# A macaron block on eight cores: one more group by squares, six rows' statistics on ScalarE, and new orders on every engine

## The chip, the cores and the metric

One Trainium2 chip, all eight cores. Each core computes one of the eight sequences of the batch and has a copy of the weights, so the cores share no data. The time is the device time of the slowest core, in microseconds (us), a median over runs. The engines are called PE (TensorE), DVE (VectorE), ACT (ScalarE), POOL (GpSimd) and SP (SyncE, which issues the DMAs).

## The reference

Per sequence x is [2048, 512]. `ffn` is a tree of depth 8 with 256 leaves; it stands before and after a gated recurrence over time.

```python
x = x + 0.5 * ffn(layernorm(x))          # stage 1
x = x + recurrence(layernorm(x))         # stage 2
x = x + 0.5 * ffn(layernorm(x))          # stage 3

def recurrence(x):
    r, i = sigmoid(x @ Wa + ba), sigmoid(x @ Wx + bx)
    at = sigmoid(Lam) * exp(-r * log(8.0))
    bt = sqrt(1 - at * at) * (i * x)
    return scan(y[t] = at[t] * y[t-1] + bt[t])

def ffn(x):
    gate = sigmoid((x @ Wq.T) @ routers.T)   # 255 inner nodes
    prob = product of gate or 1 - gate along the path to each of 256 leaves
    return (prob @ leaf_values) @ Wout.T + Wout_b
```

## The kernel before

The 16 tiles of 128 tokens are five groups of 2, 4, 4, 4, 2 tiles, numbered 0 to 4. Each group goes through stage 1, 2 and 3; the groups overlap. The stages' normalised inputs are n1, n2, n3. Every large product is split into fp16 parts, a high part ("hi", made by ACT) and a low part ("lo", made by POOL or DVE), and takes three fp16 products on PE.

In the head the weights are prepared: `w1` is Wq times the routers (four steps over k, which wait for the loads `wq` k and routers), `w2` is leaf values times Wout (two halves of four steps), and a power of two as a scale for each weight is found from maxima (`factors`) that DVE takes, that PE turns into a row ("peak1", "peak2", "peaks") and spreads again ("scale1", "scale2", "scales").

Statistics: `row_stats` (BN_STATS, one DVE instruction a tile) and `row_moments` (BN_AGGR), then on POOL `row_scales` and `row_shift`, then `norm_row` on ACT or `normalise_row` on POOL, one instruction a tile.

To be multiplied, the normalised rows have to be turned, channels onto partitions. There are two ways. In the groups named in `DIRECT` PE turns them: `rows1`, `rows2`, `rows3` chunks of PE transposes into PSUM, from which ACT makes hi and a copy (`rows_hi`). In the others DVE turns 32x32 squares (`transpose_squares`), SP moves the squares by four DMAs (`move_squares`), and ACT makes hi from the result (`columns_hi`). For n3 the groups 3 and 4 are direct.

PE's steps for group g: `logits1` (g, pair), `leaves1` (transposes of the leaf probabilities, halves 0 and 1), `ffn1` (g, tile), then the gates of stage 2: "pair" (g) is r and i for channel chunk 0 (in group 4 r for chunks 0 and 1), "r" (g, c) and "i" (g, c) the others; `y` (g, tile) turns the recurrence's state back, and needs all four scans of the group; then `logits3`, `leaves3`, `ffn3`. DVE's steps: `tree_1`, `tree_3` (15 instructions each), `leaves1_lo`, `leaves3_lo`, `add_ffn1`, `gate_input` (after ACT's `i_gate`), `scale_input` (after ACT's `roots`), `scan`, `add_recurrence` (after `y`), `finish` (after `ffn3`; its rows are stored by SP).

Nothing schedules at run time. PE's order is the list ORDER, those of the other engines are the written sequences of calls; every engine takes its instructions strictly in that order, and semaphores hold it where an input or a buffer isn't ready. A PSUM bank is given to each PE step in turn, so a step also waits until the step eight places back has been read.

## Time and profile before

| what | us |
|---|---|
| median of 3 runs | 237.7 (235.75 to 256.81) |
| the profiled execution, whole | 236.63 |
| its span, slowest core (3) | 234.7 |
| spans of the other cores | 230.7 to 233.9 |
| PE busy in the span | 217.7 |
| DVE, ACT, POOL busy | 194.1, 166.8, 95.1 |

The span is the time from the first to the last instruction of a core; the whole execution is 1.9 us longer. The granted clock is the share of full speed that PE's clock had, 0.993 on core 3.

### The profile page before, as it was taken

The numbers are of one execution on the slowest core, as the hardware profiler recorded it, in microseconds if no ns is written. First come the engines' busy times: TensorE is split into PE (matmuls) and PEld (weight loads), VectorE is DVE, ScalarE is ACT, GpSimd is POOL, SyncE is SP. The second block draws the span as 40 slices with busy tenths as digits, with TensorE's granted clock in tenths as the row PEclk, the third lists the DMA queues.
The fourth block names the chain that finished last, engine by engine and source line by source line (L and its number), as shares of the span: only waits on it lengthen the run. The fifth ranks groups of instructions, "written<-read, shape, count | busy, mean of one in ns | idle before, by whom it ended". The sixth has DMA issues, their size and how long they took to land. (4 is left out here: it accounts for less than half of the span.)

```text
span 234.7 us, 3957 instructions; the slowest of 8 cores (230.7 to 234.7 us)
## 1 busy us (share of the span) xinstructions
PE 217.7 (93%) x1342; PEld 139.9 (60%) x1342; DVE 194.1 (83%) x485; ACT 166.8 (71%) x275; POOL 95.1 (41%) x131
## 2 busy tenths in 40 slices
PE   5959986899998999999999999999999999899894
PEld 5947542677486445654444855445947887587541
DVE  4545989999989996758797998995999998973993
ACT  3410028887834897997966989999899999857210
POOL 1602019472640898730607821725314163274000
PEclk9997999999999999999999999999999999999999
DMA  5999980007004452065040052160043420031235
GB/s 121 222 284 315 346 312 15 0 3 179 1 3 62 120 103 79 0 134 137 0 89 1 4 102 76 17 165 0 0 92 61 121 92 0 3 116 62 89 145 215
DMA packets 11829, 22.80 MB, mean 97 GB/s; under 512 B 1185, under 2 KB 2977, under 8 KB 11554
## 3 DMA queue, kind: packets, MB, share of 16 engines
q1 hardware_dynamic: 11664, 22.55, 35.0%
q8 instruction: 11, 0.18, 0.3%
q14 instruction: 8, 0.07, 0.1%
q10 hardware_dynamic: 146, 0.01, 0.0%
HBM read 9.44 MB, written 4.19 MB: 58 GB/s over the span
## 5 line engine op out<-in xcount | busy, mean ns | idle before, releaser
L575 ACT ACTIVATE norm<-resid,shift,rstd 128x512 f32<-128x512 f32 x32 | 28.1, 931 | 5.4 <-POOL shift L386 5.3
L904 DVE BATCH_NORM_STATS2 stats<-resid 128x6 f32<-128x512 f32 x48 | 30.6, 678 | 1.6 <-DMA resid<-in_x 1.4
L413 POOL TENSOR_TENSOR n2l<-cols,n2h 128x512 f16<-128x512 f32 (+1 forms) x20 | 19.0, 976 | 26.4 <-ACT n2h L583 25.0
L1470 PE MATMUL psum<-n2h,wah 128*128 128x512 f16 (+1 forms) x80 | 25.5, 337 | 0.7 <-ACT n2h L511 0.5
L1470 PE MATMUL psum<-n2h,wxl 128*128 128x512 f16 (+1 forms) x80 | 25.8, 336 | 0.0
L1470 PE MATMUL psum<-n2h,wxh 128*128 128x512 f16 (+1 forms) x80 | 25.8, 336 | 0.0
L1470 PE MATMUL psum<-n2h,wal 128*128 128x512 f16 (+1 forms) x80 | 25.4, 336 | 0.0
L376 POOL TENSOR_SCALAR var_eps<-moments 128x4 f32<-128x4 f32 (+1 forms) x15 | 5.4, 359 | 48.9 <-DVE moments L909 48.5
L557 ACT ACTIVATE gate<-psum,scales 128x512 f32<-128x512 f32 x16 | 10.6, 684 | 13.8 <-PE psum L1507 6.3
L1476 PE MATMUL psum<-n2l,wxh 128*128 128x512 f16 (+1 forms) x80 | 19.0, 336 | 0.0
L1476 PE MATMUL psum<-n2l,wah 128*128 128x512 f16 (+1 forms) x80 | 18.8, 337 | 0.0
L949 DVE SCALAR_TENSOR_TENSOR prob<-gate,prob 128x8 f32<-128x8 f32 (+5 forms) x100 | 16.6, 208 | 1.7
L1009 DVE TENSOR_TENSOR_SCAN state<-decay,carry,state 128x512 f32<-128x512 f32 (+1 forms) x16 | 17.6, 1145 | 0.1
L413 POOL TENSOR_TENSOR n3l<-norm,n3h 128x512 f16<-128x512 f32 (+1 forms) x12 | 11.7, 999 | 14.6 <-ACT n3h L583 14.5
L517 ACT ACTIVATE tanh_r<-psum,columns_s,scales 128x512 f32<-128x512 f32 (+1 forms) x20 | 13.6, 688 | 5.4 <-PE psum L1476 5.2
L1020 DVE SCALAR_TENSOR_TENSOR resid<-psum,scales,resid 128x512 f32<-128x512 f32 x16 | 11.5, 742 | 6.5 <-PE psum L1476 6.5
L922 DVE TENSOR_TENSOR resid<-psum,resid 128x512 f32<-128x512 f32 x16 | 10.4, 680 | 6.5 <-PE psum L1572 6.5
L404 POOL TENSOR_SCALAR norm<-resid,neg_mean,rstd 128x512 f32<-128x512 f32 x16 | 15.3, 991 | 0.4
L381 POOL TENSOR_TENSOR rstd<-var_eps,minus_half 128x4 f32<-128x4 f32 (+1 forms) x15 | 14.9, 991 | 1.2
L1034 DVE STREAM_TRANSPOSE squares<-norm 128x512 uint32<-128x512 uint32 x20 | 13.4, 695 | 2.3 <-ACT norm L575 1.8
L413 POOL TENSOR_TENSOR n1l<-norm,n1h 128x512 f16<-128x512 f32 (+1 forms) x12 | 11.7, 997 | 8.1 <-ACT n1h L583 8.0
L547 ACT ACTIVATE tanh_i<-psum,columns_s,scales 128x512 f32<-128x512 f32 (+1 forms) x20 | 13.4, 683 | 2.1 <-PE psum L1476 1.4
(153 smaller groups left out, 580.7 us busy)
## 6 DMA issues: line engine op xcount, KB each, us to landing
norm<-squares SPq DMA_DIRECT2D x16, 256.0 KB, 4.4
out_x<-resid SPq DMA_DIRECT2D x7, 512.0 KB, 2.8
resid<-in_x SPq DMA_DIRECT2D x3, 1024.0 KB, 18.7
cols<-squares_b SPq DMA_DIRECT2D x12, 256.0 KB, 4.4
resid<-in_x SPq DMA_DIRECT2D x2, 512.0 KB, 12.5
norm<-in_w_q SPq DMA_DIRECT2D x4, 256.0 KB, 8.7
norm<-in_w_out SPq DMA_DIRECT2D x2, 512.0 KB, 11.5
decay<-in_w_a SPq DMA_DIRECT2D x1, 1024.0 KB, 21.7
```

Source lines behind the costliest of these rows:

```text
L381: nc.gpsimd.tensor_tensor(rstd[n][:, rows(g)], var_eps[n][:, rows(g)], minus_half[:, 0:size], ALU.pow).then_inc(row_scale[n], 1)
L404: nc.gpsimd.tensor_scalar(to, of, neg_mean[n][:, at:at + 1], rstd[n][:, at:at + 1], ALU.add, ALU.mult).then_inc(normed[n], 1)
L413: nc.gpsimd.tensor_tensor(split_view(nl[n][:, k, :], g), by_token(columns_of(n, g), g, k), split_view(nh[n][:, k, :], g), ALU.subtract).th ...
L517: nc.scalar.activation(tanh_r[c % 2][:, tokens(g)], psum[:, gate_bank(g, c, 0), tokens(g)], ACT.Tanh, bias=ba_half[:, c:c + 1], scale=act_ ...
L547: nc.scalar.activation(tanh_i[c % 2][:, tokens(g)].rearrange("p (q t j) -> p t q j", q=QUADS, t=SIZES[g]), split_view(psum[:, gate_bank(g, ...
L575: nc.scalar.activation(to, of, ACT.Identity, bias=shift[n][:, at:at + 1], scale=rstd[n][:, at:at + 1]).then_inc(normed[n], 1)
L904: nc.vector.bn_stats(stats[n][:, at, :], resid[:, at, :]).then_inc(stat[n], 1)
L949: nc.vector.scalar_tensor_tensor(under[:, :, :, side], t, sign_of, probs[:, 0:size, n:2 * n], ALU.add, ALU.mult)\
L1009: nc.vector.tensor_tensor_scan(state[:, c, tokens(g)], decay[:, c, tokens(g)], state[:, c, tokens(g)], carry[:, c:c + 1] if g else 0.0, AL ...
L1034: nc.vector.transpose(to[:, :, :, t * SQ:(t + 1) * SQ].rearrange("p r k j -> p k r j").bitcast(u32), norm[n][:, t, :].rearrange("p (k r j) ...
L1470: nc.tensor.matmul(o, *pairs_[q], start=(q == 0), stop=False)
L1476: last = nc.tensor.matmul(o, *pairs_[q], start=False, stop=stop)
```

## The change

- n3 of group 3 leaves `DIRECT`: its rows go by squares on DVE and a move by SP, not by PE.
- For tiles 2 and 3 of group 1 and all four of group 2 the statistics of stage 1 are made by ACT: `mean_row` (a Copy with a sum), `mean_bias`, `spread_row` (a Square with a sum), in place of BN_STATS and BN_AGGR on DVE.
- The bound for the leaf values is a sum of absolute values by ACT (`leaves_sums`) in place of a maximum by DVE (`leaves_peak`); the factor it is multiplied with becomes P in place of D.
- A step ("busy", IDLE) of three idle matmuls can stand anywhere in ORDER; it stands ahead of rows2 (0,3).
- The orders of PE, ACT, DVE, POOL and SP are written anew, from the first loads to the last additions.

```diff
-    DIRECT = {1: (0, 1), 2: (0,), 3: (LAST - 1, LAST)}
+    DIRECT = {1: (0, 1), 2: (0,), 3: (LAST,)}
+    ACT_ROWS = {1: (2, 3), 2: (0, 1, 2, 3)}
...
+    IDLE = 3
...
+        def by_act(n, g):
+
+            return len(ACT_ROWS.get(g, ())) if n == 1 else 0
+
+        def act_tiles(n, g):
+
+            return sum(by_act(n, i) for i in range(g + 1))
...
+            load_routers(0)
             load(0)
             load_wq(0)
-            load_routers(0)
+            load_wq(1)
             load_routers(1)
-            for t in range(1, 4):
-                load_wq(t)
+            load_wq(3)
+            load_wq(2)
...
+            load_wx()
             load_wa()
-            load_wx()
             load(3)
+            move_squares(1, 2)
             load(4)
-            move_squares(1, 2)
...
             move_squares(3, 2)
+            move_squares(3, 3)
             store(0, 2)
...
             def row_scales(n, g):
                 mv, size = moments[n], SIZES[g]
-                pool.wait_ge(moment[n], FIRST[g + 1])
+                pool.wait_ge(moment[n], FIRST[g + 1] - act_tiles(n, g))
+                if by_act(n, g):
+                    pool.wait_ge(act_moment, act_tiles(n, g))
...
+            def mean_row(g, t):
+                at = FIRST[g] + t
+                act.wait_ge(loaded_x[g], 16)
+                nc.scalar.activation(squares_b[:, t * D:(t + 1) * D], resid[:, at, :], ACT.Copy, scale=1.0 / D,
+                                     accum_out=moments[1][:, at, 0:1]).then_inc(act_mean, 1)
+
+            def mean_bias(g):
+                act.wait_ge(act_mean, act_tiles(1, g))
+                first, end = FIRST[g] + ACT_ROWS[g][0], FIRST[g + 1]
+                nc.scalar.activation(spread_bias[:, first:end], moments[1][:, first:end, 0], ACT.Copy,
+                                     scale=-D ** -0.5).then_inc(act_bias, 1)
+
+            def spread_row(g, t):
+                at = FIRST[g] + t
+                act.wait_ge(act_bias, sum(i <= g for i in ACT_ROWS))
+                nc.scalar.activation(squares[:, t * D:(t + 1) * D], resid[:, at, :], ACT.Square, scale=D ** -0.5,
+                                     bias=spread_bias[:, at:at + 1], accum_out=moments[1][:, at, 1:2])\
+                  .then_inc(act_moment, 1)
...
+            def leaves_sums():
+                act.wait_ge(differences, 1)
+                nc.scalar.activation(squares[:, 0:LEAVES * KD].rearrange("p (k n) -> p k n", k=KD), leaves_t[:, :, :],
+                                     ACT.Abs, accum_out=factors[:, LEAVES_FACTOR:LEAVES_FACTOR + 1])\
+                  .then_inc(w2_factors, 1)
...
             def row_moments(n, g):
-                dve.wait_ge(stat[n], FIRST[g + 1])
-                for at in range(FIRST[g], FIRST[g + 1]):
+                dve.wait_ge(stat[n], FIRST[g + 1] - act_tiles(n, g))
+                for at in range(FIRST[g], FIRST[g + 1] - by_act(n, g)):
                     nc.vector.bn_aggr(moments[n][:, at, :], stats[n][:, at, :]).then_inc(moment[n], 1)
...
             SQUARES_USER = {(2, 2): (2, 1), (2, 3): (2, 2), (2, 4): (2, 3),
-                            (3, 0): (1, 3), (1, 4): (3, 0), (1, 3): (1, 2), (3, 1): (1, 4), (3, 2): (3, 1)}
+                            (3, 0): (1, 3), (1, 4): (3, 0), (1, 3): (1, 2), (3, 1): (1, 4), (3, 2): (3, 1), (3, 3): (3, 2)}
...
-            def leaves_peak():
-                dve.wait_ge(differences, 1)
-                factor_peak(LEAVES_FACTOR, leaves_t[:, :, :], w2_factors)
-
...
-                link(nc.vector.tensor_scalar(peak_row[:, W2_COL], peak_row[:, W2_COL], float(D), bias_peak[:, :],
+                link(nc.vector.tensor_scalar(peak_row[:, W2_COL], peak_row[:, W2_COL], float(P), bias_peak[:, :],
```

Of the orders three places. PE in the head, before: L1421 are the w1 products (four to a step), L1487 rows0, L1434 the maxima's row, L1452 the w2 products.

```order
L1411 MATMUL psum<-ident 128x128 x18
L1421 MATMUL psum<-root,norm 128x255 x4
L1487 MATMUL psum<-ident,norm 128x128 x8
L1434 MATMUL psum<-ident,factors 1x128 x3
L1421 MATMUL psum<-root,norm 128x255 x8
L1441 MATMUL psum<-scale_rows,ones_row 128x3
L1452 MATMUL psum<-norm,root 128x512 x4
```

PE in the same place now (w1 is L1471, rows0 L1537, the maxima's row L1484, w2 L1502):

```order
L1461 MATMUL psum<-ident 128x128 x18
L1471 MATMUL psum<-root,norm 128x255 x12
L1484 MATMUL psum<-ident,factors 1x128 x3
L1471 MATMUL psum<-root,norm 128x255 x4
L1537 MATMUL psum<-ident,norm 128x128 x8
L1491 MATMUL psum<-scale_rows,ones_row 128x3
L1502 MATMUL psum<-norm,root 128x512 x3
```

Three of the four w1 steps now stand ahead of the maxima's row, which had two ahead of it, and the last w2 step of the first half has gone behind scale2. (Of before, the row of w1 (1) between rows0 and the maxima reads like the first and is left out.)

ACT in the head, before: from the first rows' hi (L629) over w1_hi (L505), tanh_1 (L557) and w2_hi (L640) to the two maxima of w_x and w_a (L621).

```order
L629 ACTIVATE n1h<-psum 128x2x256 x2
L505 ACTIVATE w1h<-psum,scales 128x4x255
L557 ACTIVATE gate<-psum,scales 128x512
L640 ACTIVATE w2h<-psum,w_scales 128x512 x2
L511 ACTIVATE leaf1h<-psum 128x256 x2
L621 ACTIVATE wxh,peak<-state 128x2048
L621 ACTIVATE wah,peak<-decay 128x2048
```

ACT there now, the second part of the same stretch, from tanh_1 (L590) on; L518 are mean_row, L530 spread_row, L524 mean_bias:

```order
L590 ACTIVATE gate<-psum,scales 128x512
L530 ACTIVATE squares,moments<-resid,spread_bias 128x512
L518 ACTIVATE squares_b,moments<-resid 128x512 x2
L673 ACTIVATE w2h<-psum,w_scales 128x512
L544 ACTIVATE leaf1h<-psum 128x256
L524 ACTIVATE spread_bias<-moments 128x4
L654 ACTIVATE wxh,peak<-state 128x2048
L654 ACTIVATE wah,peak<-decay 128x2048
L530 ACTIVATE squares,moments<-resid,spread_bias 128x512 x2
```

The rows' sums stand between the steps that were there: two mean rows ahead of each w2_hi, mean_bias and a spread row ahead of the maxima, two more spread rows behind them (rows that would repeat are left out).

DVE in the tail, before: from the last scans of group 3 (L1009) over the additions (L922), statistics (L904) and moments (L909) to the scans of group 4; L991 is gate_input, L1002 scale_input.

```order
L1009 SCALAR_TENSOR_TENSOR state<-decay,carry,state 128x512 x2
L1020 SCALAR_TENSOR_TENSOR resid<-psum,scales,resid 128x512
L966 TENSOR_TENSOR leaf3l<-psum,leaf3h 128x512 x2
L922 TENSOR_TENSOR resid<-psum,resid 128x512 x4
L904 BN_STATS stats<-resid 128x6 x4
L1015 COPY carry<-state 128x4
L909 BN_AGGR moments<-stats 128x2 x4
L991 SCALAR_TENSOR_TENSOR cols_0<-tanh_i,cols_0 128x4x64 x2
L1002 TENSOR_TENSOR state<-cols_0,root 128x256 x2
L1009 SCALAR_TENSOR_TENSOR state<-decay,carry,state 128x256 x2
L946 TENSOR_SCALAR prob<-gate 128x4 x2
```

DVE there now; L1086 are the squares of group 3's n3, L998 is the first of tree_3 (2):

```order
L1061 SCALAR_TENSOR_TENSOR state<-decay,carry,state 128x512 x2
L1018 TENSOR_TENSOR leaf3l<-psum,leaf3h 128x512
L974 TENSOR_TENSOR resid<-psum,resid 128x512 x4
L956 BN_STATS stats<-resid 128x6 x4
L961 BN_AGGR moments<-stats 128x2 x4
L1043 SCALAR_TENSOR_TENSOR cols_0<-tanh_i,cols_0 128x4x64 x2
L1086 STREAM_TRANSPOSE squares<-norm 128x4x4x32 x4
L1054 TENSOR_TENSOR state<-cols_0,root 128x256 x2
L1061 SCALAR_TENSOR_TENSOR state<-decay,carry,state 128x256
L998 TENSOR_SCALAR prob<-gate 128x4 x2
```

The four squares have come between the moments and group 4's first scale, and tree_3 (2), which stood between the second and the third scan of group 4, stands behind all four. On PE in this place y (3) has gone ahead of i (4,0) and i (4,1), i (4,3) ahead of logits3 (2), y (4) ahead of ffn3 (1), and the rows3 chunks of group 3 are gone.

## Rows read from the trace of the kernel before

**Rows 1.** The page's head: the span, and each engine's busy time.

```profile
span 234.7 us, 3957 instructions; the slowest of 8 cores (230.7 to 234.7 us)
PE 217.7 (93%) x1342; PEld 139.9 (60%) x1342; DVE 194.1 (83%) x485; ACT 166.8 (71%) x275; POOL 95.1 (41%) x131
```

**Rows 2.** PE's waits: who was waited for, us in total, times, longest.

```profile
PE psum L1434 <- DVE factors L1092: 2.6, 1, 2.6
PE psum L1526 <- DVE leaf L949: 1.8, 2, 1.1
PE psum L1434 <- ACT wah L621: 1.1, 1, 1.1
...
PE psum L1564 <- ACT norm L575: 0.7, 1, 0.7
...
PE psum L1476 <- POOL n3l L413: 0.5, 2, 0.4
```

**Rows 3.** One stretch: its length, busy PE, PEld, DVE, ACT, POOL, PEclk, DMA, GB/s.

```profile
18.00:24.00 6.00, 6.00 (x19) 4.17 (x18) 3.56 (x12) 1.08 (x1) 1.15 (x1) 0.72 1.03 325
```

**Rows 4.** Timeline of PE in the head: start, us, what [idle before].

```profile
22.25 0.38 PE L1441 MATMUL psum<-scale_rows,ones_row 1*128 1x3 f32 x2
...
34.57 0.38 PE L1526 MATMUL psum<-ident,leaf 128*128 128x128 f32 x2
...
40.26 0.38 PE L1434 MATMUL psum<-ident,peak 128*1 128x128 f32 x2 [1.11 <-ACT wah L621]
```

**Rows 5.** Timeline of DVE in the head.

```profile
15.43 1.22 DVE L1092 TENSOR_REDUCE factors<-norm 128x1 f32<-128x1024 f32 x1 [2.97 <-DMA norm<-in_w_q]
...
26.18 2.46 DVE L904 BATCH_NORM_STATS2 stats<-resid 128x6 f32<-128x512 f32 x4
...
41.42 0.39 DVE L1052 TENSOR_REDUCE peak_row<-psum 1x2 f32<-1x256 f32 x1
```

**Rows 6.** ACT's timeline (sums with a readout, a plain Square), and x's loads.

```profile
36.23 1.90 ACT L621 ACTIVATE wxh<-state 128x2048 f16<-128x2048 f32 x1
38.03 0.19 ACT L621 ACTIVATION_READ_ACCUMULATOR wxh<-state 128x1 f32 x1
...
161.40 0.62 ACT L536 ACTIVATE root<-decay 128x512 f32<-128x512 f32 x1
...
resid<-in_x SPq DMA_DIRECT2D x3, 1024.0 KB, 18.7
```

**Rows 7.** A stretch of the tail as in rows 3, and DVE's timeline around it.

```profile
171.00:186.30 15.30, 15.07 (x106) 10.11 (x104) 14.99 (x31) 15.25 (x27) 2.80 (x6) 1.00 0.46 104
...
175.75 2.64 DVE L1034 STREAM_TRANSPOSE squares<-norm 128x512 uint32<-128x512 uint32 x4
...
188.12 2.47 DVE L922 TENSOR_TENSOR resid<-psum,resid 128x512 f32<-128x512 f32 x4
```

**Rows 8.** Timeline of PE in the tail.

```profile
187.17 1.91 PE L1572 MATMUL psum<-ident,state 128*128 128x128 f32 x16
...
211.91 0.60 PE L1476 MATMUL psum<-w1h,n3l 128*128 128x256 f16 x4
212.35 0.83 PE L1564 MATMUL psum<-ident,norm 128*128 128x128 f32 x6
```

**Rows 9.** Timelines of ACT and POOL in the tail, and the moves of n3's squares.

```profile
174.12 2.21 ACT L575 ACTIVATE norm<-resid,shift,rstd 128x512 f32<-128x512 f32 x3
...
191.35 1.28 ACT L616 ACT_TABLE_LOAD   x1
192.65 1.06 ACT L616 ACTIVATE root<-root 128x1024 f32<-128x1024 f32 x1
...
193.48 0.27 POOL L376 TENSOR_SCALAR var_eps<-moments 128x4 f32<-128x4 f32 x1 [1.89 <-DVE moments L909]
...
195.32 0.69 POOL L386 TENSOR_TENSOR shift<-neg_mean,rstd 128x4 f32<-128x4 f32 x1
...
norm<-squares SPq DMA_DIRECT2D x16, 256.0 KB, 4.4
```

More of the change, by code:

```diff
@@ L1218, in _ @@
             gate_weights_lo(3)
+            gate_input(0, 0)
             for t in range(4):
@@ L1221, in _ @@
             tree_1(2)
-            gate_input(0, 0)
             row_moments(1, 3)
@@ L1240, in _ @@
+            scale_input(0, 1)
             row_moments(2, 2)
-            for t in range(4):
-                scale_input(0, t)
-            for t in range(4):
+            scale_input(0, 2)
+            for t in range(3):
                 scan(0, t)
+            scale_input(0, 3)
+            scan(0, 3)
             add_recurrence(0, 0)
+            row_moments(1, 4)
+            gate_input(1, 0)
+            add_recurrence(0, 1)
             row_stats(3, 0, 0)
-            add_recurrence(0, 1)
@@ L1248, in _ @@
-            row_stats(3, 0, 1)
             for t in range(3):
                 transpose_squares(2, 2, t)
+            row_stats(3, 0, 1)
+            carry_on(0)
             row_moments(3, 0)
             transpose_squares(2, 2, 3)
+            tree_1(3)
             transpose_squares(3, 0, 0)
             transpose_squares(3, 0, 1)
-            tree_1(3)
             leaves1_lo(3, 0)
             leaves1_lo(3, 1)
+            gate_input(1, 1)
+            gate_input(1, 2)
+            add_ffn1(3, 0)
@@ L1258, in _ @@
+            add_ffn1(3, 1)
+            gate_input(1, 3)
+            row_stats(2, 3, 0)
+            row_stats(2, 3, 1)
+            add_ffn1(3, 2)
+            add_ffn1(3, 3)
+            row_stats(2, 3, 2)
+            row_stats(2, 3, 3)
+            row_moments(2, 3)
             transpose_squares(1, 4, 0)
+            transpose_squares(1, 4, 1)
             for t in range(4):
-                gate_input(1, t)
+                scale_input(1, t)
             for t in range(4):
-                add_ffn1(3, t)
@@ L1263, in _ @@
-            transpose_squares(1, 4, 1)
-            carry_on(0)
+                scan(1, t)
+            gate_input(2, 0)
+            carry_on(1)
             for t in range(4):
-                row_stats(2, 3, t)
-            scale_input(1, 0)
-            scan(1, 0)
+                add_recurrence(1, t)
+            transpose_squares(2, 3, 0)
+            for t in range(4):
+                row_stats(3, 1, t)
             for t in range(1, 4):
-                scale_input(1, t)
-            row_moments(2, 3)
@@ L1272, in _ @@
[L1272 to L1284 removed]
+                transpose_squares(2, 3, t)
@@ L1337, in _ @@
             scan(3, 3)
-            finish(0, 1)
             leaves3_lo(1, 0)
-            leaves3_lo(1, 1)
             for t in range(4):
@@ L1344, in _ @@
                 row_stats(3, 3, t)
-            carry_on(3)
             row_moments(3, 3)
+            finish(0, 1)
             gate_input(4, 0)
             gate_input(4, 1)
+            carry_on(3)
+            leaves3_lo(1, 1)
+            for t in range(4):
+                transpose_squares(3, 3, t)
             scale_input(4, 0)
@@ L1351, in _ @@
             scan(4, 0)
-            scan(4, 1)
-            tree_3(2)
             gate_input(4, 2)
@@ L1356, in _ @@
             scale_input(4, 2)
+            scan(4, 1)
+            scan(4, 2)
             scale_input(4, 3)
-            scan(4, 2)
             scan(4, 3)
-            for t in range(3):
-                finish(1, t)
+            tree_3(2)
+            finish(1, 0)
             add_recurrence(4, 0)
@@ L1366, in _ @@
             row_moments(3, 4)
+            finish(1, 1)
+            finish(1, 2)
             leaves3_lo(2, 0)
@@ L1379, in _ @@
             finish(3, 0)
-            finish(3, 1)
             leaves3_lo(4, 0)
             leaves3_lo(4, 1)
+            finish(3, 1)
+            carry_on(4)
             finish(3, 2)
```

325 lines of the change are left out of this document (160 added, 165 removed), and 38 rows, old and new, of the table ORDER.

## The prediction

> **What bounds the kernel now.** I read the page's first part, then PE's waits, then the waits in the order of the program. PE is busy for 93% of a span of 234.7 us, DVE for 83% [rows 1], and from the first gate products on PE stops only where another engine is late. So the time is PE's own work plus its waits, and an edit pays only where it takes work off PE or shortens a wait. The waits that have a name [rows 2]: 2.6 us for the maxima of the factors (DVE), 1.8 us in two for a finished tree, 1.1 us for ACT's maximum of w_a, 0.7 us for the normalised rows of rows3 (3,·). The first costs twice: after it the granted clock of 18 to 24 us is 0.72, PE being busy for all 6 us [rows 3], so part of them ran at 1.2 GHz instead of 2.4, and 0.28 x 6 = 1.7 us of full speed were lost. The cores lie between 230.7 and 234.7 us [rows 1]; the slowest is the one that had this wait.
>
> I work in three stretches, in the times of the slowest core: head (to the step "peaks" at 40.26 us), middle (to the end of logits3 (1), 170.1), tail.
>
> **Head.** Removed from DVE: six BN_STATS at 0.6 us each and the leaves' maximum, 1.21 us [rows 5]. Added to ACT: six Copy and six Square over 128x512 with a sum, two small ones, and one Abs over 128x1024. No row shows a 128x512 with a sum; the nearest are plain Square and Copy of 128x512 (0.62 us) and Abs with a sum over 128x2048, 1.90 us long [rows 6]; a readout of some 0.2 us comes on top where nothing covers it. So 0.6 us, at most 0.62 + 0.19 = 0.8. ACT is busy for 1.08 of the 6 us from 18 to 24 us [rows 3], which covers the first of them, but not all: mean_row (2,0) stands ahead of w2_hi (0), and spread_row (2,0) and mean_bias (2) ahead of wx_peak and wa_peak, for which PE waits.
> PE's own order: w1 (2) now precedes the maxima, so on the late core PE waits for the last load itself and not for the load plus a reduction of 1.22 us [rows 5]: about 2.0 us of idle time in place of 2.6. scale1, at 22.25 us before, comes at 20.1 us with no fall of the clock and at 21.8 with one. From scale1 to the leaf transposes PE took 12.3 us [rows 4], 0.4 of it the wait for the copied scales, which w2 (0,3), now between, covers; rest 11.6 with small changes. So the last w2 product ends at 31.7 to 33.4. Behind it ACT has w2_hi 0.6, two leaf halves and their wait 0.9, mean_bias 0.2, spread_row 0.6, and the two maxima 2 x 1.90: 6.3 us with gaps. The step "peaks" falls at 38.0 to 39.7 us, and I take the middle, 38.8: -1.5 us. At ends of -2.3 and -0.6.
> The loads are the same bytes; routers and x swap places, x (4) goes behind move_squares (1,2), which waits for DVE until about 50 us, while x (4) is read at 66 us: nothing.
>
> **Middle.** After "peaks" DVE is free to read the maxima at once, where its reduction began at 41.42 us, 1.16 later, behind row_stats (2,0,1) [rows 5]; rows1 follows at once too. Against this ACT has two spread rows (1.2 us) ahead of rows_hi (1,1,0) and one more in between, which eats what ACT waited there (1.4 us). Both taken together I count 0.9 us less up to the first late product of logits1 (1,0): -0.9. The three idle matmuls are 6 records, some 0.65 us; ACT is still at rows_hi (2,0,·) there, for which PE would wait anyway, so I cost them at nothing, and at 0.65 if that cover is gone. leaves1 (2) keeps its wait, since the chain ahead of it (additions, statistics, POOL, four norm rows, tree) is unchanged. leaves1 (3) loses its 0.5 us, since tree_1 (3) now stands ahead of the two transposes of squares (3,0). logits3 (0) loses 0.45, since i (2,1) now fills its wait for POOL. Middle: -1.9 us (ends -2.6, and 0 if the queues of ACT push back what is won).
>
> **Tail.** Removed: 16 transposes of rows3 (3,·) on PE, 16 x 0.109 = 1.75 us with the 0.7 us wait ahead of them [rows 2]; the four copies on ACT. (Four records of 128x256, a transpose's length too, take 0.44 us from start to start [rows 8], so 0.109 each, and a gate chunk of the last group, 12 of them, 1.31.) The norm rows take 0.74 us each where a group goes by squares [rows 9]. Added: 4 transposes on DVE, 2.64 us [rows 7], and 4 DMAs, 4.4 us from issue to landing [rows 9]. The landing hides: it has from the last squares to logits3 (3,0), over 10 us by what follows.
> What does not hide is DVE. tree_3 (1) starts when logits3 (1) is through, at 171.0 us, and from there DVE is busy for 14.99 of 15.30 us, up to the end of the last scan of group 3 [rows 7]; the new order has the same work in that stretch (tree, 2 scale, 4 squares, one finish, 2 scans, 2 gates, 2 scale, 2 scans), so it ends at 186.3 again. But PE now wants y (3,0) ahead of i (4,0) and i (4,1): it stood at 187.17 us [rows 8]; less 2 x 1.31 us and less 0.6 us of waits in between, PE is there at 184.1. A new wait of 2.2 us.
> Then y (4,0): PE's work up to it is y (3) 1.75, i (4) 4 x 1.31 = 5.24, logits3 (2) 5.24, so PE is there at 186.3 + 12.2 = 198.6. DVE: leaf 0.6, four additions 2.4, four statistics 2.4, moments 0.3: 192.0. POOL's scales and shift 2.6 us [rows 9]: 194.6. Four norm rows 2.9: 197.5. The last square 198.2. Behind the squares, which wait for the norm rows, are queued all of group 4's own steps: scale 2 x 0.33, scan 0.66, two gates 0.67, three scans and two scales 2.65: 202.9 us. A new wait of 4.3 us; without any waiting on ACT and POOL DVE's bare sum still gives 200.8. Before, y (4,0) stood no earlier, but with the four ffn3 (1), i (4,3) and the rows3 chunks already done. Now after y (4), at 203.8, come ffn3 (1) 5.2, leaves3 (2) 0.9 and logits3 (3) 5.24: it ends at 215.1. Before it ended at 212.35, where rows3 (4,0) begins [rows 8]. Tail: +2.8 us (+0.6 by the bare sum). What follows is the same, with the same 1.1 us wait for the last tree.
> The clock is the open price. After the wait of 2.6 us the clock fell and took 1.7 us [rows 2, 3]. The wait here is longer, but no row shows one in this part of the program. Between 0 and 1.7 us; I take the middle, 0.9.
>
> **A rule against the sum.** ACT's switch to the square root's table and back stands twice between i_gate (4,1) and i_gate (4,2). The rows show 1.28 us, with the square root starting 1.30 us after the load began [rows 9], so nothing but the load, and my sum has 1.28 for each. The Trainium skill (ScalarE: Activation LUTs, What ACT_TABLE_LOAD costs) puts every switch at 2.66 us, the load and a drain of 1.38; by it gate_input (4,2) would come 2.0 us later than in my sum, and the whole at 238.9. The trace does not agree.
>
> **Sum.** The profiled execution took 236.63 us around its span of 234.7. -1.5 - 1.9 + 2.8 + 0.9 = +0.3: 236.9 us. The three runs have a median of 237.7 and a lowest of 235.75, so the profiled one is typical, and the forecast is no change. A measurement of this kernel tells some 2% (4.7 us) from no change.
>
> **Rivals.**
> 1. The waits of the tail don't appear, because DVE gets through sooner than my walk (ACT or POOL serve it earlier, or the order of DVE has more room than I see). Then the tail loses 1.75 of transposes, 0.8 ahead of them and 0.5 us at logits3 (3) [rows 2]: 236.63 - 3.4 - 3.1 = 230.1 us. For it: PE was nearly without waits in the tail before, and the new order is written as if y (4) could follow logits3 (2). Against it: the bare sum of DVE's rows. Chance 0.2.
> 2. ACT's queue in the head turns the gain round. At 0.8 us for each of the nine sums ahead of wx_peak, with x (1) and x (2) landing 18.7 us after their issue [rows 6], w2_hi (1) and with it wx_peak slip by 3 us, and "peaks" comes at 41.8 us. It decides from where these sums and their waits end later than the last w2 product. PE then idles over 3 us ahead of "peaks", and the clock falls there (+1.7) and again at y (4) (+1.7): 236.63 + 1.5 - 1.9 + 1.7 + 2.8 + 1.7 = 242.4 us, slower. For it: PE waits for wa_peak even now, 1.1 us [rows 2]. Against it: ACT is all but idle just ahead of that [rows 3]. Chance 0.12.
> 3. The clock falls at y (3) as well as at y (4): i (4,0) and i (4,1) take double, roots (4) and the norm rows slip by 1.0: 236.63 - 3.4 + 2.8 + 1.7 + 1.0 = 238.7 us. Chance 0.12.
> 4. A switch of tables holds ACT for longer than its load. If it were twice the 1.28 us of the load, then of the first switch 0.6 shows (the rest lies in ACT's wait for POOL's shift) and of the second all of 1.28, and gate_input (4,2) and y (4) slip by 1.9: 236.9 + 1.9 = 238.8 us. Against it: the square root 1.30 us after the load's start [rows 9]. Chance 0.03. This is the result that the Trainium skill (ScalarE: Activation LUTs, What ACT_TABLE_LOAD costs) gives.
> The forecast has the rest, 0.53.
>
> **Range.** With the tail's bare sum and no fall of the clock, and the head's better end, the forecast's case reaches down to 236.63 - 2.3 - 1.9 + 0.6 = 233.0; half of rival 1 is to be taken in, to 231.2. Above, rivals 3 and 4 and the lower half of rival 2 give 241. Chances: faster by over 2% is rival 1 with a little of the forecast's lower end, 0.21; slower by over 2% is the upper half of rival 2 and what I have not thought of, 0.1; within 2%, 0.69.
>
> **What would show it.** Right: in the profile after, PE has a wait of about 2 us ended by DVE's scan ahead of y (3,0) and one of about 4 us ahead of y (4,0); the four squares on DVE stand between the moments and group 4's scale; no wait ahead of leaves1 (3); the step "peaks" near 38.8 us, released by ACT. Wrong: y (4,0) directly behind logits3 (2) (rival 1), "peaks" beyond 40.3 us (rival 2), or half the clock in slices other than those behind the two waits.

## The result, and the profile after

The changed kernel takes 261.5 us (median of 6 executions, 259.87 to 262.09) against 237.38 us: a ratio of 1.103, with a 95% interval of 1.0975 to 1.109. The forecast was 236.9 us, no change. Every execution of the changed kernel had cores with the low clock shown below, so its time is theirs; of the kernel before two of six took 256.8 and 256.9 us, a time at which its executions in the runs below always have such cores, and the ratio leaves these two out. So 1.103 sets executions with such cores against executions without; with such cores on both sides it is 261.5 to 256.9, or 1.018.

The page of the changed kernel, slowest core (1): its head and, of the 40 slices, TensorE's granted clock in tenths. It answers to [rows 1].

```profile
span 260.1 us, 3952 instructions; the slowest of 8 cores (234.3 to 260.1 us)
PE 242.6 (93%) x1332; PEld 151.0 (58%) x1332; DVE 194.6 (75%) x476; ACT 172.5 (66%) x299; POOL 91.5 (35%) x131
PEclk9986888888888888888888888889999989999999
```

PE's busy time has grown by 25 us with ten fewer instructions, while DVE's grew by 0.5 us and ACT's, with 24 more instructions, by 5.7. So PE's own work has become longer, and the row of the clock says how: it is 8, once 6, from the third slice to the 27th. The cores of the same execution:

```profile
core: us from the first to the last instruction, mean granted TensorE clock
core 0: 259.9 us, clock 0.867
core 1: 260.1 us, clock 0.874
core 2: 259.6 us, clock 0.872
core 3: 257.5 us, clock 0.884
core 4: 238.6 us, clock 0.979
core 5: 237.2 us, clock 0.986
core 6: 237.9 us, clock 0.986
core 7: 234.3 us, clock 0.985
```

Four cores are 20 us behind the other four, and these four are within a few us of before. Core 3, cut at the two points where its clock changes (columns as in [rows 3]):

```profile
8.00:14.60 6.60, 5.38 (x30) 4.72 (x30) 2.87 (x5) 0.00 (x0) 3.53 (x5) 1.00 0.99 334
14.60:173.90 159.30, 156.26 (x778) 88.78 (x777) 122.71 (x299) 113.03 (x198) 61.83 (x83) 0.81 0.34 86
173.90:200.00 26.10, 26.10 (x178) 17.54 (x177) 19.81 (x46) 24.17 (x38) 10.78 (x16) 1.00 0.13 26
```

and core 7 in the same stretch:

```profile
14.60:173.90 159.30, 154.15 (x935) 93.70 (x933) 136.77 (x340) 135.03 (x233) 72.16 (x99) 1.00 0.34 88
```

For 159.3 us core 3 is granted 0.81 of the clock, neither of the two levels of 1.2 and 2.4 GHz, and gets through 778 products where core 7 gets through 935. In the records it is 0.8125, on cores 0 to 3 from 14.2, 14.4 and 14.6 us on. The Trainium skill (TensorE: Matmul & The Clock Gate, Seeing it yourself) describes a limit of 13/16 = 0.8125 of the clock that a whole die gets when three of its cores run dense matmuls, held while the load lasts. The value agrees. Two other things of it don't, in the runs below: it came to two cores of a die without the other two, and with the same kernel it lasted 159.3 us here and 15.1 us or less on another chip. Nor did the load end it here: from 173.9 us on core 3 is busy for 26.10 of 26.10 us at full clock.

What PE did when it fell, core 3:

```profile
10.31 5.61 PE L1471 MATMUL psum<-root,norm 128*128 128x255 f32 x24 [1.22 <-DMA norm<-in_w_q]
15.74 0.57 PE L1484 MATMUL psum<-ident,factors 128*1 128x128 f32 x3
16.13 2.27 PE L1471 MATMUL psum<-root,norm 128*128 128x255 f32 x8
18.23 1.23 PE L1537 MATMUL psum<-ident,norm 128*128 128x128 f32 x8
```

The three w1 steps that the change puts in a row are the first line: 24 records without a gap, and the clock falls inside the third step. The fourth step (8 records) then takes 2.27 us; on core 7 it takes 1.89.

But what a core does itself doesn't decide. Core 2 fell at 14.4 us in the same execution while its PE was idle, behind two w1 steps:

```profile
9.72 3.61 PE L1471 MATMUL psum<-root,norm 128*128 128x255 f32 x16
14.51 2.35 PE L1471 MATMUL psum<-root,norm 128*128 128x255 f32 x8 [1.18 <-DMA norm<-in_w_q]
```

and core 4, like cores 5, 6 and 7, had the whole row of 24 and kept 1.00 through it:

```profile
9.76 5.33 PE L1471 MATMUL psum<-root,norm 128*128 128x255 f32 x24
...
20.30 0.38 PE L1491 MATMUL psum<-scale_rows,ones_row 1*128 1x3 f32 x2 [2.08 <-DVE scale_rows L1130]
```

So a row of 24 on the core itself is neither enough for the fall nor needed; here the four cores of one die fell together, within 0.4 us.

### The profile page after: what moved, and what is told of

The parts are those of the page before. It is cut to its first block, busy times and chain, and to the rows that moved or that the text cites. A ratio compares the mean times of both kernels' runs of the same rounds, so it can differ in the third digit from the quotient of the medians.

```text
span 260.1 us, 3952 instructions; the slowest of 8 cores (234.3 to 260.1 us)
## 1 busy us (share of the span) xinstructions
PE 242.6 (93%) x1332; PEld 151.0 (58%) x1332; DVE 194.6 (75%) x476; ACT 172.5 (66%) x299; POOL 91.5 (35%) x131
## 4 chain that ended last, share of the span: by engine, by line
PE 65%; DVE 13%; DMA 7%; ACT 6%; SPq 3%; POOL 2%; issue 2%; ACTq 0%; DVEq 0%; POOLq 0%
PE psum L1520 35%; PE psum L1526 18%; DMA norm<-in_w_out 5%; PE psum L1502 4%; PE psum L1622 3%; DMA norm<-squares 2%; DVE prob L1001 2%; DVE state L1061 2%; DVE squares L1086 2%; PE psum L1576 2%; POOL n3l L428 2%; PE psum L1614 1%; SPq L333 1%; SPq L306 1%; DVE n1l L1018 1%
## 5 line engine op out<-in xcount | busy, mean ns | idle before, releaser
L1520 PE MATMUL psum<-n2h,wxh 128*128 128x512 f16 (+1 forms) x80 | 28.5, 369 | 1.6 <-DVE resid L1072 1.6
L956 DVE BATCH_NORM_STATS2 stats<-resid 128x6 f32<-128x512 f32 x42 | 26.7, 677 | 2.6 <-DMA resid<-in_x 2.6
L1520 PE MATMUL psum<-n2h,wxl 128*128 128x512 f16 (+1 forms) x80 | 28.5, 369 | 0.0
L1520 PE MATMUL psum<-n2h,wah 128*128 128x512 f16 (+1 forms) x80 | 28.3, 371 | 0.0
L1520 PE MATMUL psum<-n2h,wal 128*128 128x512 f16 (+1 forms) x80 | 28.3, 370 | 0.0
L590 ACT ACTIVATE gate<-psum,scales 128x512 f32<-128x512 f32 x16 | 10.8, 687 | 22.5 <-PE psum L1526 14.3
L428 POOL TENSOR_TENSOR n3l<-norm,n3h 128x512 f16<-128x512 f32 (+1 forms) x16 | 16.1, 1035 | 21.1 <-ACT n3h L616 21.1
L974 DVE TENSOR_TENSOR resid<-psum,resid 128x512 f32<-128x512 f32 x16 | 10.6, 686 | 15.9 <-PE psum L1622 15.8
L1526 PE MATMUL psum<-n2l,wah 128*128 128x512 f16 (+1 forms) x80 | 21.1, 369 | 0.0
L1061 DVE TENSOR_TENSOR_SCAN state<-decay,carry,state 128x512 f32<-128x512 f32 (+1 forms) x16 | 17.4, 1130 | 0.0
L1520 PE MATMUL psum<-w2h,leaf1h 128*128 128x512 f16 x36 | 15.4, 429 | 1.6 <-DVE w2l L1197 1.1
L1086 DVE STREAM_TRANSPOSE squares<-norm 128x512 uint32<-128x512 uint32 x24 | 15.8, 689 | 1.0 <-ACT norm L608 1.0
L1520 PE MATMUL psum<-w2l,leaf1h 128*128 128x512 f16 x36 | 15.5, 430 | 0.0
```

The costliest lines, as they stand in the source:

```text
L428: nc.gpsimd.tensor_tensor(split_view(nl[n][:, k, :], g), by_token(columns_of(n, g), g, k), split_view(nh[n][:, k, :], g), ALU.subtract).th ...
L590: nc.scalar.activation(gates[:, 2 * j:2 * j + 2, :].rearrange("p t n -> p (t n)"), psum[:, banks[j], :], ACT.Tanh, scale=act_scale[:, W_1: ...
L956: nc.vector.bn_stats(stats[n][:, at, :], resid[:, at, :]).then_inc(stat[n], 1)
L1061: nc.vector.tensor_tensor_scan(state[:, c, tokens(g)], decay[:, c, tokens(g)], state[:, c, tokens(g)], carry[:, c:c + 1] if g else 0.0, AL ...
L1086: nc.vector.transpose(to[:, :, :, t * SQ:(t + 1) * SQ].rearrange("p r k j -> p k r j").bitcast(u32), norm[n][:, t, :].rearrange("p (k r j) ...
L1520: nc.tensor.matmul(o, *pairs_[q], start=(q == 0), stop=False)
```

## The tail on a core that kept its clock

Core 5 (237.2 us) is where the rest of the prediction can be read; it is one of the four that kept their clock in the head, and not the slowest of them (core 4, 238.6 us). PE's waits, who for, us, times, longest (it answers to [rows 2]):

```profile
PE psum L1622 <- DVE state L1061: 4.8, 2, 2.7
...
PE psum L1576 <- DVE leaf L1001: 1.7, 2, 1.0
PE psum L1471 <- DMA norm<-in_w_q: 1.7, 1, 1.7
PE psum L1484 <- ACT wah L654: 1.6, 1, 1.6
...
PE psum L1520 <- DVE resid L1072: 0.6, 1, 0.6
```

Its timeline of PE at the three late steps, y (3), i (4,2) and y (4):

```profile
183.03 2.68 PE L1622 MATMUL psum<-ident,state 128*128 128x128 f32 x16 [2.15 <-DVE state L1061]
...
189.92 0.28 PE L1520 MATMUL psum<-n2h,wxh 128*128 128x256 f16 x1 [0.64 <-DVE resid L1072]
...
200.66 1.51 PE L1622 MATMUL psum<-ident,state 128*128 128x128 f32 x8 [2.65 <-DVE state L1061]
```

and DVE beside it:

```profile
180.51 2.46 DVE L1061 TENSOR_TENSOR_SCAN state<-decay,carry,state 128x512 f32<-128x512 f32 x2
...
189.14 0.72 DVE L1072 SCALAR_TENSOR_TENSOR resid<-psum,scales,resid 128x512 f32<-128x512 f32 x1
...
192.99 2.82 DVE L1086 STREAM_TRANSPOSE squares<-norm 128x512 uint32<-128x512 uint32 x4 [1.76 <-ACT norm L608]
...
199.85 0.75 DVE L1061 TENSOR_TENSOR_SCAN state<-decay,carry,state 128x256 f32<-128x256 f32 x1
```

The two new waits of the forecast are there: 2.15 us at y (3,0), until the last scan of group 3, and 2.65 us at y (4,0), behind the four squares and all of group 4's scans. The middle line is a wait that the forecast had missed: i (4,2) needs the PSUM bank of ffn3 (0,1), which the new order of DVE reads only behind the moments of group 3. Behind two of the waits PE's clock fell to 1.2 GHz as well, each time in a stretch of 10 us (core 5):

```profile
170.00:180.00 10.00, 10.00 (x73) 6.99 (x72) 9.97 (x16) 9.97 (x18) 2.56 (x4) 1.00 0.38 69
180.00:190.00 10.00, 7.21 (x48) 5.80 (x46) 9.66 (x18) 8.51 (x21) 5.03 (x7) 0.83 0.19 60
...
200.00:210.00 10.00, 9.34 (x47) 5.48 (x48) 8.68 (x26) 3.04 (x6) 4.18 (x4) 0.83 0.40 120
```

In [rows 7] PE had no idle time to speak of here and kept a clock of 1.00.

## Experiments: what brings the clock down

Kernels of one group ran on one chip, with the kernel before beside them. I count the executions in which a pair of cores has a mean clock below 0.90 (a "low pair").

**Undo one part each, do one part alone.** PE's first steps as before:

```diff
-    ORDER = [("busy", WARM_UP), ("w1", 0), ("w1", 1), ("w1", 2), ("peak1", 0), ("w1", 3), ("rows0", 0), ("rows0", 1),
+    ORDER = [("busy", WARM_UP), ("w1", 0), ("rows0", 0), ("rows0", 1), ("w1", 1), ("peak1", 0), ("w1", 2), ("w1", 3),
```

> The changed kernel with PE's first eight steps in the order of before (w1 (0), the two rows0 steps, w1 (1), the maxima's row, w1 (2), w1 (3)); all else as changed. Theory A, that three w1 steps in a row bring a die's granted clock to 0.81 at 14.4 us: the clock stays at 1.00 and the time is 237 to 240 us. Theory B (the order of the loads) and theory C (ACT's new sums) expect 260 us, with cores of a mean clock of 0.87, as in the changed kernel. Theory D, that it is the chip and not the kernel, expects the kernel before at 260 us as often as this one.

The statistics by DVE again (`ACT_ROWS = {}`, the calls of mean_row, mean_bias and spread_row out, six row_stats and row_moments (1,2) back in):

> The changed kernel with the statistics of the six rows made by DVE again, as before; the leaf factor's sum stays on ACT. Theory C (ACT's sums in the head, which make ACT busier while PE runs w1) expects cores with a mean clock over 0.98 and 238 us or some 1 to 2 us more for the work given back to DVE. Theories A and B expect 260 us with cores at 0.87.

The first loads as before:

```diff
-            load_routers(0)
             load(0)
             load_wq(0)
-            load_wq(1)
+            load_routers(0)
             load_routers(1)
-            load_wq(3)
-            load_wq(2)
+            for t in range(1, 4):
+                load_wq(t)
```

> The changed kernel with the first loads in the order of before (x 0, wq 0, routers 0 and 1, wq 1 to 3). Theory B (the new order of loads lets all cores start the w1 products together and without a wait) expects mean clocks over 0.98 and 237 to 240 us; theories A and C expect 260 us with cores at 0.87.

The kernel before with the new order of PE's first steps, so the first diff read from its + line to its - line, and nothing else:

> The kernel before with only PE's first eight steps in the changed order (three w1 steps in a row, the maxima's row, the fourth, then rows0). Theory A expects cores at a mean clock of 0.87 and 257 to 260 us in every execution. Theories B and C expect 235 to 238 us, with the clock at 0.99, as before.

| kernel | median us | executions with a low pair |
|---|---|---|
| changed, old w1 order | 238.33 | 1 of 10 |
| changed, statistics on DVE | 261.92 | 4 of 5 |
| changed, old loads | 260.35 | 4 of 4 |
| before, new w1 order alone | 260.42 | 5 of 6 |
| before | 237.27 | 5 of 13 |

Theories B and C fall: neither the loads nor the statistics take the low pairs away. Theory A holds from both sides: eight entries of PE's order bring the low pairs, from 5 of 13 to 5 of 6 in the kernel before and from 1 of 10 to all or nearly all in the changed one, and taken back they leave a ratio to before of 1.0074 (1.0046 to 1.0102). Against theory D stands the kernel before, on the same chip at 237.27 us. Its own 5 of 13 say that low pairs don't need the new order; it makes them the rule. In the kernel before with the new order alone the clock of cores 4 and 5 falls at 14.3 and 14.1 us, so in the same place as in the changed kernel, and the other six cores have the same row of 24 and keep theirs. In the changed kernel with the old w1 order PE has this in place of that row (core 3):

```profile
9.57 1.89 PE L1471 MATMUL psum<-root,norm 128*128 128x255 f32 x8
12.49 1.10 PE L1537 MATMUL psum<-ident,norm 128*128 128x128 f32 x8 [1.04 <-POOL norm L419]
13.43 1.89 PE L1471 MATMUL psum<-root,norm 128*128 128x255 f32 x8
15.15 0.49 PE L1484 MATMUL psum<-ident,factors 128*1 128x128 f32 x3
15.48 3.61 PE L1471 MATMUL psum<-root,norm 128*128 128x255 f32 x16
```

**How many in a row.** The two rows0 steps behind the first or behind the second w1 step of the changed kernel:

```diff
-("w1", 0), ("w1", 1), ("w1", 2), ("peak1", 0), ("w1", 3), ("rows0", 0), ("rows0", 1),
+("w1", 0), ("rows0", 0), ("rows0", 1), ("w1", 1), ("w1", 2), ("peak1", 0), ("w1", 3),
```

> The changed kernel with only the two rows0 steps moved: w1 (0), rows0 twice, w1 (1), w1 (2), the maxima's row, w1 (3). Theory A1, that it takes three w1 steps in a row, expects no core below a mean clock of 0.98 and 238 us. Theory A2, that any two w1 steps in a row by about 14 us are enough once the wait for the maxima is behind them, expects pairs of cores at 0.87 and 260 us in most executions.

```diff
+("w1", 0), ("w1", 1), ("rows0", 0), ("rows0", 1), ("w1", 2), ("peak1", 0), ("w1", 3),
```

> The changed kernel with w1 (0), w1 (1), rows0 twice, w1 (2), the maxima's row, w1 (3). A1 (three in a row are needed) expects 238 us and no pair at 0.87; A2 expects 260 us in most executions. If this one is slow and the kernel with rows0 after the first w1 isn't, the time at which the second w1 comes decides.

Behind the first: 238.91 us, 1 of 11, ratio 1.0108 (1.0070 to 1.0146). Behind the second: 260.16 us, 5 of 5. PE in the first of the two, which has two w1 steps in a row as well (core 3):

```profile
9.67 1.89 PE L1471 MATMUL psum<-root,norm 128*128 128x255 f32 x8
11.65 1.09 PE L1537 MATMUL psum<-ident,norm 128*128 128x128 f32 x8
12.58 3.61 PE L1471 MATMUL psum<-root,norm 128*128 128x255 f32 x16
```

and in the second (core 3, clock 0.81 from 14.4 us on):

```profile
9.91 3.61 PE L1471 MATMUL psum<-root,norm 128*128 128x255 f32 x16
13.35 1.03 PE L1537 MATMUL psum<-ident,norm 128*128 128x128 f32 x8
14.22 2.22 PE L1471 MATMUL psum<-root,norm 128*128 128x255 f32 x8
```

Neither A1 nor A2 as written: with two steps in a row from 12.6 us on the low pairs are rare, with two from 9.9 us on they come in every execution. In this second kernel cores 2 to 5 fell and 0, 1, 6, 7 didn't, a pair of each die.

**Not rows0 but room.** Four matmuls of the identity in rows0's place:

```diff
-("w1", 0), ("w1", 1), ("w1", 2), ("peak1", 0), ("w1", 3), ("rows0", 0), ("rows0", 1),
+("w1", 0), ("busy", 4), ("w1", 1), ("w1", 2), ("peak1", 0), ("w1", 3), ("rows0", 0), ("rows0", 1),
```

> The changed kernel, its three w1 steps and rows0 where the change puts them, with four matmuls of the identity (0.87 us, as long as the two rows0 steps) between w1 (0) and w1 (1). Theory A3, that what counts is when the second w1 step begins (12.6 us and later stayed at full clock, 11.1 us did not), expects no pair of cores at 0.87 and 238 to 239 us. If it takes rows0's own place, or fewer products of w1 in all, it expects 260 us as the changed kernel.

238.63 us, 1 of 4, on a second chip, on which the kernel before had a low pair in 16 of 25. That is what theory A3 expects, from 0.87 us of matmuls of the identity between the first two w1 steps. But it is four executions, and the changed kernel itself has none on this chip (it had 7 of 7 for the result, and 8 of 9 on the fourth chip). That a moment of other work in this place is enough is likely, not shown; whether it counts because the matmuls of the identity are lighter than w1's or because the second step begins later, no run separates.

**What the products draw.** Zeros as w1's moving operand (so w1's value is left out):

```diff
-                                            routers_t[:, k, :], start=(k == 0), stop=(k == KD - 1))
+                                            zeros[:, :], start=(k == 0), stop=(k == KD - 1))
```

> The changed kernel with the routers replaced by a tile of zeros as the operand that moves through PE in the w1 products: the same instructions at the same times, a product of zero (it leaves out w1's value, so every gate is 0.5). If the limit at 14.4 us answers to what the products draw, and not to how densely PE is busy, no core falls to 0.81 there and the time is 236 to 238 us. If it answers to PE's being busy, most executions have pairs at 0.87 and 260 us.

It had a low pair in 7 of 12, 256.43 us, with nothing beside it that tells how many the changed kernel has on this chip. So twice more, with controls:

> The changed kernel with zeros as the moving operand of the w1 products (it leaves out w1's value). If what the products draw decides, it has far fewer executions with a pair below 0.9 than the changed kernel beside it (under half), and a fall that it has comes later than 14.4 us. If PE's being busy decides, as many as the changed kernel, at 14.4 us.

> The changed kernel, unchanged, as the control of the zeros on the same chip: pairs at 0.87 in all or nearly all executions, 260 to 262 us, whatever the chip.

> The kernel before, unchanged, for a trace of its own executions with a low clock and for its share of them on this chip. If its falls are the same event, a fallen core's clock goes to 0.81 at 14 to 15 us, in or behind w1 (1), and stays there for 159 us. If they are another event, the fall is elsewhere. Share of executions with such a pair: 0.2 to 0.65 by the chips so far; time 236 to 257 us.

> The changed kernel with zeros as the moving operand of the w1 products (it leaves out w1's value). If what the products draw decides: under half as many executions with a pair below 0.9 as the changed kernel beside it, and no fall at 14 us. If PE's being busy decides: as many, at 14 us. If there is no such fall in the control either, the question stays open.

> The changed kernel, unchanged, as the control of the zeros on one chip. On a chip like the first two: pairs of cores at 0.87 in nearly all executions, the fall at 14 to 15 us, 260 us. On one like the third: 244 to 250 us, the clock at 0.81 in the gates.

On the third chip there was nothing to compare (next section). On the fourth: zeros 3 of 4 (259.83 us), changed 8 of 9 (260.31), before 4 of 7 (256.27). That is no "under half", and so the expectation for a limit that answers to what the products draw is not met. But no execution of the zeros with a low pair left a trace, and the kernel before has nearly as many beside it without the new order (16 of 25 and 4 of 7). So these low pairs may have begun elsewhere than in w1, and the question stays open; a tile of zeros on one side is all that was tried. The Trainium skill (TensorE: Matmul & The Clock Gate, Seeing it yourself) has it that all-zero operands don't trip the limit; the runs neither show nor refute that, as the other operand kept its values.

**A third chip, another rule.** There none of the 10 + 13 executions of before, nor any of the changed kernel, had a pair below 0.90, and the times are other ones: before 240.29 and, run again as a kernel of its own, 239.56, changed 246.52, zeros 245.21 us. The limit comes here too, but for 15 us or less at a time, and in the gates. Before, core 0:

```profile
24.00:87.70 63.70, 56.42 (x368) 35.91 (x366) 59.76 (x166) 42.95 (x75) 33.93 (x46) 1.00 0.38 104
87.80:102.90 15.10, 15.10 (x87) 9.52 (x86) 8.52 (x20) 14.22 (x23) 8.75 (x12) 0.81 0.25 51
103.00:156.00 53.00, 52.83 (x284) 27.97 (x283) 45.89 (x108) 45.35 (x71) 22.58 (x28) 1.00 0.27 64
156.70:171.70 15.00, 15.00 (x89) 9.88 (x88) 10.77 (x20) 12.23 (x21) 6.28 (x7) 0.81 0.00 0
```

The changed kernel's core 0 has four such stretches, before's two. In its w1 steps only cores 6 and 7 fell, from 17.7 and 17.5 us on and for 3.3 and 3.8 us (core 7 below), on core 7 in the fourth step and not the third:

```profile
17.40:21.40 4.00, 3.75 (x16) 2.47 (x16) 3.35 (x13) 2.63 (x5) 0.56 (x1) 0.82 0.95 224
```

The kernel before against itself had a ratio of 0.9954 (0.9917 to 0.9991) here. So differences of half a per cent, here and below, tell nothing, though an interval leaves out 1.

## Experiments: what the rest of the change is worth

**The old tail.** The old w1 order, and from the last additions on the orders of before on PE, ACT, DVE and SP:

```diff
-    DIRECT = {1: (0, 1), 2: (0,), 3: (LAST,)}
+    DIRECT = {1: (0, 1), 2: (0,), 3: (LAST - 1, LAST)}
...
-             ("r", 4, 3), ("ffn3", 0, 1), ("leaves3", 1, 1), ("y", 3, 0), ("y", 3, 1), ("y", 3, 2), ("y", 3, 3),
-             ("i", 4, 0), ("i", 4, 1), ("i", 4, 2), ("i", 4, 3), ("logits3", 2, 0), ("logits3", 2, 1), ("y", 4, 0),
+             ("r", 4, 3), ("ffn3", 0, 1), ("leaves3", 1, 1), ("i", 4, 0), ("i", 4, 1), ("y", 3, 0), ("y", 3, 1), ("y", 3, 2),
+             ("y", 3, 3), ("i", 4, 2), ("logits3", 2, 0), ("logits3", 2, 1), ("i", 4, 3), ("ffn3", 1, 0),
```

> The changed kernel with PE's old first steps, and from the last additions on the orders of PE, ACT, DVE and SP of before, group 3's n3 turned by PE again: what is new in the head (ACT's sums, the loads) and in the middle alone. The prediction's terms, head -1.5 and middle -1.9 against before and tail +2.8 for what is undone here, expect 237.3 - 3 = 234 us. If the tail's waits cost nothing, it expects 238.3, as the kernel with the old w1 order alone.

234.51 us, 0 of 7, ratio 0.9914 (0.9882 to 0.9947): faster than both kernels on the first chip, though by less than the 2% that the forecast called no change. Against the old w1 order alone it is 1.0074 / 0.9914 = 1.016, or 3.8 us (by the two intervals some 2.8 to 4.8), which is what the new tail costs. On the third chip it is 242.32 us against 240.29, slower: core 0 has four stretches at 0.81 there in place of two. That is no chance: the mean clock of cores 0 to 3 is 0.952 to 0.962 in all 9 executions, and 0.968 to 0.976 in all 23 of before. Cores 4 to 7 are no slower there (234.0 us, the median of their spans, against 234.2 and 234.6). That a fuller middle meets the limit more often is how I read it; why it does is not shown.

> The kernel with the old w1 order and the old tail: 234.5 us and no core at a low clock, whatever the kernel before does on this chip (0 of 7 and, without its idle matmuls, 0 of 10 so far). If its freedom was the first chip's, it has as many executions with a pair at 0.88 as the kernel before.

**y later.** The old w1 order, i (4,0) and i (4,1) ahead of y (3) again, and ffn3 (1,0) and (1,1) ahead of y (4):

> The changed kernel with PE's old first steps and two moves in PE's order: i (4,0) and i (4,1) again ahead of y (3), and two of the four ffn3 (1) steps ahead of y (4). The theory that PE waits 2.2 us at y (3,0) and 2 to 3 us at y (4,0) for DVE's scans expects both waits gone or under 0.5 us, no half clock behind them, and some 3 us less than with the old w1 order alone: 235 us. If DVE's chain comes later by as much (it gets i (4,0) no sooner), the waits move on and the time stays at 238.

237.29 us, 0 of 12, ratio 1.0034 (1.0006 to 1.0062): 0.9 us less than the old w1 order alone, of 3 expected, and with intervals that overlap. PE has this in place of the waits at y (core 6):

```profile
182.27 1.91 PE L1622 MATMUL psum<-ident,state 128*128 128x128 f32 x16
188.88 0.39 PE L1520 MATMUL psum<-n2h,wxh 128*128 128x256 f16 x1 [4.70 <-DVE resid L1072]
```

y (3) no longer waits, but i (4,2) waits 4.7 us for the bank that finish (0,1) frees: the wait that I had missed takes their place. The half clock isn't gone either. On core 6 it lasts twice as long as each of the falls on core 5 above:

```profile
188.10:194.90 6.80, 6.02 (x29) 4.17 (x30) 5.78 (x14) 6.32 (x8) 1.78 (x4) 0.50 0.01 4
```

The old tail has finish (0,1) directly behind the scans of group 3 and neither this wait nor a low clock in 180 to 200 us on any core.

**The small parts.**

> The kernel with the old w1 order and the old tail, without the three idle matmuls ahead of rows2 (0,3). The prediction costs them at nothing, as ACT's rows_hi (2,0) is late there anyway: 234.5 us, the same within 0.3. If that cover is gone: 233.9 us. If they hold PE's clock up: slower, with half the clock behind the wait there.

> The kernel with the old w1 order and the old tail, with the six rows' statistics made by DVE again. The prediction's view that they free DVE for the head (six BN_STATS of 0.6 us) and cost ACT no more than what it has free expects 1.0 to 2.5 us more than with ACT's: 235.5 to 237 us. If ACT's queue is what sets the maxima's step (peaks), the step comes earlier here and the time is 234.5 or less.

235.49 us without the idle matmuls (0 of 10, ratio 0.9976, 0.9912 to 1.0040) and 235.39 with the statistics on DVE (1 of 10, ratio 0.9956, 0.9910 to 1.0002), on the second chip, where the old tail itself was not run: they don't differ from each other by their times. The traces tell more. Start of a step in us, median of the eight cores, one execution of each kernel:

| step | before | old tail | its stats on DVE | without idle |
|---|---|---|---|---|
| scale1 | 18.4 | 19.0 | 19.1 | 18.6 |
| peaks | 37.7 | 37.3 | 37.5 | 36.9 |
| logits1 (1,0) | 40.9 | 39.7 | 41.2 | 39.4 |
| pair (0) | 48.2 | 47.7 | 49.0 | 46.7 |
| leaves1 (1,0) | 54.4 | 53.1 | 54.3 | 52.7 |
| logits3 (1,0) | 162.6 | 160.4 | 161.5 | 160.4 |
| y (4,0) | 202.1 | 200.9 | 202.0 | 201.1 |
| leaves3 (4,0) | 220.5 | 219.3 | 220.4 | 219.5 |

ACT's statistics bring 1.1 us by leaves3 (4), all of it won by logits1 (1,0). The idle matmuls cost 0.7 us from peaks to pair (0) (10.4 against 9.8), and nothing any more from peaks to leaves1 (1,0) (15.8 against 15.8).

**What the rest of the change does to the low pairs.** The seven kernels with rows0 or idle matmuls between the first two w1 steps and the rest of the new head have fewer of them than the kernel before beside them: on the first chip 2 of 40 against 10 of 36 (the old w1 order, rows0 after the first w1 step, the old tail, y later), on the second 2 of 24 against 16 of 25 (the idle matmuls after the first w1 step and the two small parts). There the median of before is itself 256.09 us, and that of the old tail without idle matmuls 235.49. The statistics on ACT aren't the reason (1 of 10 without them), nor the idle matmuls ahead of rows2 (0,3) (0 of 10 without them). Whether it is the loads, the bound by ACT or the new orders of head and middle was not tried.

## Why the prediction was wrong, step by step

- **The step that failed** is in the head: "w1 (2) now precedes the maxima, so on the late core PE waits for the last load itself", priced as a gain. Its price is the clock, and the sum had for that only +0.9, "0 to 1.7", a fall to 1.2 GHz behind a wait in the tail. What came was a limit to 0.81 on four cores, 20 to 24 us on each of them. "Half the clock in slices other than those behind the two waits" was a sign of being wrong; the fall was in other slices, but to 0.81. The rows of before showed no clock but the 0.72 of [rows 3] and 1.00; the highest of its three times, 256.81 us, was there to be asked about, and I left it out of the sum.
- **That same step gained nothing without the fall.** scale1 was put at 20.1 us and came at 20.1 on core 5 (PE waits 0.9 us for it), against 22.25 on the slowest core before. But the other seven had it at 17.6 to 19.4: I had taken the one late core for all. Of the four cores that kept their clock now, three have it at 20.1 to 20.3, one at 17.4. On core 5 DVE has a maximum for w_out until 17.3 us and decay_bias, 1.2 us more, ahead of the scale, and an earlier end of w1 doesn't move those. Cores 4 and 6 wait 2.1 and 2.6 us for the scale, and behind it their clock fell to 1.2 GHz for 3.4 us. In the kernel before with the new w1 order the one execution without a low pair takes 240.64 us against 237.27; in its trace, of another execution, all eight cores wait over 4 us for the scale, core 0 like this:

```profile
22.98 0.38 PE L1441 MATMUL psum<-scale_rows,ones_row 1*128 1x3 f32 x2 [4.24 <-DVE scale_rows L1078]
```

- **ACT's sums**, 0.6 us each: in core 5's timeline the Copies start 0.61 us apart (28.41, 29.02, 29.63) and a Square takes 0.71 (27.70 to 28.41), the readout of 0.19 covered. That is inside the 0.6 to 0.8 of the forecast. "peaks" came at 38.35 us there, released by ACT, forecast 38.8; but on cores 4 and 6, which had the wait for the scale and the fall, at 40.2, and on core 7 at 35.6.
- **Head and middle**, -3.4: the old tail shows 0.9914, -2.0 us. The head's -1.5 was the late core's; in the median it is -0.4 at peaks. The middle gained 1.8 of the 1.9 forecast (-2.2 at logits3 (1,0) in all). Of these 2.2 only 1.2 are left at y (4,0).
- **Tail and its clock**, +2.8 and +0.9: 3.8 measured. y (3,0) waits 2.15 us (2.2 forecast). y (4,0) waits 2.65 and not 4.3, since PE is late itself: from the end of group 3's scans (182.97 us on core 5) it needs 15.0 us to y (4,0) and not 12.2, while DVE needs 17.6 and not 16.6. The clock fell behind y (3) as in rival 3 (0.83 of it over 10 us, 1.7 us), and i (4,2) waited 0.64 us for finish (0,1), a DVE step whose place I had noted and whose bank I hadn't followed. So the 3.8 agrees with the forecast's 3.7 in part because misses cancel. (The bare sum of 200.8 holds three DVE steps that the walk doesn't name, finish (0,1), carry_on (3) and leaves3_lo (1,1), 1.5 us together; by the named terms it is 199.3. And 186.3 + 12.2 is 198.5, not 198.6.)
- **The idle matmuls**: nothing, as forecast, though the cover comes one step later.
- **The rivals**: none was the limit. Without it the forecast's size holds: with the old w1 order the kernel is at 1.0074 to before, and the one execution of the changed kernel itself without a low pair (fourth chip) takes 238.74 us against 236.86 to 237.27 of before, with the forecast at 1.001.

Left open: what in the w1 steps the limit answers to, and where the kernel before has its own low pairs on the first, second and fourth chip, of which no trace was caught. Open too are the place of the zeros' low pairs, and what in the rest of the change makes low pairs rarer than in the kernel before.

## What to carry to other kernels

Packing a dense stretch on all eight cores at once can have a price of its own, paid also by a core that was idle at that moment: compare the granted clock of every core and the share of executions that fall, on more than one chip, before calling a tighter order a gain or a loss, and take a lone high time among the runs of before as a warning that the kernel stands at the limit. Where one core is late, price an order on all eight, since the others pay for what the late one wins. When a new order gives PE a wait, follow each bank of the next eight steps to the instruction that frees it.

## What the runs showed of the hardware

- A granted clock of 0.8125 comes to pairs of cores (2 and 3, 4 and 5), not only to whole dies, at 13.5 to 15.3 us in the traces of the result and of the first and fourth chip. Their neighbours with the same products keep 1.00, and core 2 of the result fell with its PE idle.
- How long it lasts differs by chip with the same kernel: 159.0 to 159.9 us in these traces, 15.1 us (cores 0 to 3) or 3 to 7 us (cores 4 to 7) on the third chip.
- The cost is less than the clock says: 0.19 x 159.3 = 30 us of full speed lost on core 3, and 23.2 us between its span and core 7's. In that stretch core 3 idles 3.0 us and core 7 5.2, and behind it core 7 has the falls to 1.2 GHz (clock 0.94 from 173.9 to 234 us, 3.6 us) that core 3 doesn't have.
